# Attention and mixture kernel on one core: one store of the parts, interleaved fills, the maxima's rows through GpSimd's queue, and products on TensorE that nothing reads

## What was changed

- One store of all six parts a pair, without doubled parts (two stores for the first pair), in place of six.
- The fills read the products out of that scratch: six for a pair in place of two, and from the second pair on the rows of the three-part products and of the others are interleaved in the stack (every second row). The first pair is filled in halves of four heads, by SyncE's and ScalarE's queues, and the first scores wait for the first half alone.
- The maxima's rows go to the stack by GpSimd's queue instead of SyncE's.
- GpSimd cuts its slice of the experts' weights in the middle of the step, not near its start. On SyncE's queue stores of the first steps come ahead of the swapped mask, and the loads of x and mask ahead of the weights.
- TensorE runs fourteen products of 512 columns into `prob_banks`, which nothing reads: eleven ahead of the first scores, three behind their first quarter.

```diff
--- before.py
+++ after.py
@@ -57,7 +57,7 @@
 
 def build(nc, xc, mk, wqkvo, cols, rows, gate_w, ident, experts, expert_cols, out):
 
-    scratch = nc.dram_tensor("parts_scratch", (2, 2, QROWS, H * 2 * P), BF16, kind="Internal").ap()
+    scratch = nc.dram_tensor("parts_scratch", (2, 10 * DK, H * 2 * P), BF16, kind="Internal").ap()
 
     routing = nc.dram_tensor("routing_scratch", (E, B * P), F32, kind="Internal").ap()
 
@@ -191,6 +191,7 @@
         s_part1 = sem("s_part1")
         s_parts = sem("s_parts")
         s_scratch = sems("s_scratch", 2)
+        s_half_stack = sem("s_half_stack")
         s_stack = sems("s_stack", STACK_RING)
 
         s_score = sem("s_score")
@@ -285,7 +286,7 @@
 
         def stored(k):
 
-            return 96 * (k // 2 + 1)
+            return 16 * (k // 2 + 1) + (16 if k % 2 == 0 else 0)
 
         def act_of(n):
             return act_last[:] if n % TILES == TILES - 1 else act[:, n % Z_RING]
@@ -298,12 +299,28 @@
 
             return x.bitcast(BF16).rearrange("p g (n two) -> p g n two", two=2)[:, :, :, 1]
 
-        def rows_of(k, g):
-            return stack[64 * g:64 * g + QROWS, k % STACK_RING].rearrange("r w h t -> r w (h t)")
-
-        def products_of(k, g):
-            heads = slice(g * GROUP * 2 * P, (g + 1) * GROUP * 2 * P)
-            return scratch[k % 2, :, :, heads].rearrange("w r x -> r w x")
+        def products(k, g, n, half=slice(0, GROUP)):
+
+
+            apart_qk = (2 * PARTS - n) * DK
+            heads = slice((g * GROUP + half.start) * 2 * P, (g * GROUP + half.stop) * 2 * P)
+            src = scratch[k % 2, 0:2 * apart_qk].rearrange("(w r) x -> r w x", w=2)[0:n * DK, :, heads]
+            if k == 0:
+                row = 64 * g + {3: 0, 2: 3 * DK, 1: 5 * DK}[n]
+                rows_n = slice(row, row + n * DK)
+            else:
+                row = 64 * g + {3: 0, 2: 1, 1: 1 + 4 * DK}[n]
+                rows_n = slice(row, row + 2 * n * DK - 1, 2)
+            return stack[rows_n, k % STACK_RING, :, half].rearrange("r w h t -> r w (h t)"), src
+
+        def fill_first(eng, g):
+
+            eng.wait_ge(s_pad_k, 2)
+            eng.wait_ge(s_scratch[0], stored(0))
+            for half, done in (slice(0, G), s_half_stack), (slice(G, GROUP), s_stack[0]):
+                for n in (3, 2, 1):
+                    dst, src = products(0, g, n, half)
+                    eng.dma_start(dst, src).then_inc(done, 16)
 
         block = ctx.enter_context(nc.Block())
 
@@ -322,41 +339,34 @@
 
             def store_parts(k):
                 if k >= 2:
-                    sp.wait_ge(s_stack[(k - 2) % STACK_RING], 32 * ((k - 2) // STACK_RING + 1))
-
-                for w in (1, 0):
-                    sp.wait_ge(s_parts, k + 2 if k else 2 - w)
-                    row = 0
-                    for n in (3, 2, 1):
-
-                        parts = qk_parts[:, k % 2, 2 * PARTS - n:] if w else qk_parts[:, k % 2, 0:n]
-                        sp.dma_start(scratch[k % 2, w, row * DK:(row + n) * DK].rearrange("(n d) (h t) -> (d h) n t",
-                                                                                         d=DK, h=H), parts)\
-                            .then_inc(s_scratch[k % 2], 16)
-                        row += n
+                    if k == 2:
+                        sp.wait_ge(s_half_stack, 96)
+                    sp.wait_ge(s_stack[(k - 2) % STACK_RING], 96 * ((k - 2) // STACK_RING + 1))
+
+                for m, n in ((PARTS, 2 * PARTS), (0, PARTS)) if k == 0 else ((0, 2 * PARTS),):
+                    sp.wait_ge(s_parts, k + 2 if n - m > PARTS else 1 if m else 2)
+                    sp.dma_start(scratch[k % 2, m * DK:n * DK].rearrange("(n d) (h t) -> (d h) n t", d=DK, h=H),
+                                 qk_parts[:, k % 2, m:n]).then_inc(s_scratch[k % 2], 16)
 
             def fill_stack(k):
+                if k == 0:
+
+                    fill_first(sp, 0)
+                    return
                 if k < STACK_RING:
                     sp.wait_ge(s_pad_k, 2 * k + 2)
                 sp.wait_ge(s_scratch[k % 2], stored(k))
                 need(sp, s_shifted, 4 * (k - STACK_RING + 1))
-
-                for g in range(1 if k == 0 else 2):
-                    sp.dma_start(rows_of(k, g), products_of(k, g)).then_inc(s_stack[k % STACK_RING], 16)
+                for n in (3, 2, 1):
+                    for g in range(2):
+                        dst, src = products(k, g, n)
+                        sp.dma_start(dst, src).then_inc(s_stack[k % STACK_RING], 16)
 
             def swap_mask(k):
                 sp.wait_ge(s_mask, k + 1)
                 for a in (0, 64):
                     sp.dma_start(mask_swap[a:a + 64, k % MASK_RING], mask_add[64 - a:128 - a, k % MASK_RING])\
                         .then_inc(s_swap[k % MASK_RING], 16)
-
-            def fill_max_rows(b):
-                sp.wait_ge(s_c_t_sb, b + 1)
-                t = slice(b % 2 * P, b % 2 * P + P)
-                for g in range(2):
-                    row, part = 64 * g + QROWS, PARTS * GROUP * g
-                    sp.dma_start(stack[row:row + PARTS, b // 2 % STACK_RING, 0, :, t],
-                                 max_t[part:part + PARTS * GROUP, b % 2, :]).then_inc(s_c_row[b % 2], 16)
 
             def load_weights(k):
                 need(sp, s_wlo, k - 1)
@@ -382,24 +392,19 @@
             load_x(2)
 
             for j in range(FIRST_STEP, LAST_STEP + 1):
-                if batch_exists(2 * j + 1):
-                    fill_max_rows(2 * j + 1)
                 if pair_exists(j + 2):
                     fill_stack(j + 2)
+                if j < -1 and pair_exists(j + 3):
+                    store_parts(j + 3)
                 if pair_exists(j + 3):
                     swap_mask(j + 3)
-                if j >= 0 and j + 5 < PAIRS:
+                if 3 <= j + 5 < PAIRS:
                     load_x(j + 5)
+                if 2 <= j + 5 < PAIRS:
                     load_mask(j + 5)
                 for k in WEIGHTS_AT.get(j + 1, ()):
                     load_weights(k)
-                if batch_exists(2 * j + 2):
-                    fill_max_rows(2 * j + 2)
-                if j < 0 and 3 <= j + 5:
-                    load_x(j + 5)
-                if j < 0 and 2 <= j + 5:
-                    load_mask(j + 5)
-                if pair_exists(j + 3):
+                if j >= -1 and pair_exists(j + 3):
                     store_parts(j + 3)
 
             def fill_rows(n):
@@ -494,6 +499,14 @@
                 c = slice(k * WSLICE, (k + 1) * WSLICE)
                 pool.tensor_tensor(we_lo[:, :, c], we_in[:, k % 2], we_hi[:, :, c], ALU.subtract).then_inc(s_wlo, 1)
 
+            def fill_max_rows(b):
+                pool.wait_ge(s_c_t_sb, b + 1)
+                t = slice(b % 2 * P, b % 2 * P + P)
+                for g in range(2):
+                    row, part = 64 * g + QROWS, PARTS * GROUP * g
+                    pool.dma_start(stack[row:row + PARTS, b // 2 % STACK_RING, 0, :, t],
+                                 max_t[part:part + PARTS * GROUP, b % 2, :]).then_inc(s_c_row[b % 2], 16)
+
             pool.memset(half[:], -0.5).then_inc(s_half, 1)
             pool.memset(v_one[:], 0.0).then_inc(s_pad_v, 1)
             pool.wait_ge(s_pad_v, 1)
@@ -512,13 +525,17 @@
                 if j == FIRST_STEP + 1:
                     pool.wait_ge(s_first, N_FIRST)
                     pool.tensor_copy(ident_bf[:], ident_sb[:]).then_inc(s_ident, 1)
-                for k in weights[0:1]:
-                    cut_weights(k)
+                if batch_exists(2 * j + 1):
+                    fill_max_rows(2 * j + 1)
                 if 3 <= j + 4 < PAIRS:
                     bias_x(j + 4)
                 if pair_exists(j + 4):
                     scale1(j + 4)
                     normalise1(j + 4)
+                if batch_exists(2 * j + 2):
+                    fill_max_rows(2 * j + 2)
+                for k in weights[0:1]:
+                    cut_weights(k)
                 if pair_exists(j + 3):
                     cut_qk2(j + 3)
                 if j == FIRST_STEP + 2:
@@ -642,9 +659,7 @@
 
             for j in range(FIRST_STEP, LAST_STEP + 1):
                 if j == FIRST_STEP + 3:
-                    act_e.wait_ge(s_pad_k, 2)
-                    act_e.wait_ge(s_scratch[0], stored(0))
-                    act_e.dma_start(rows_of(0, 1), products_of(0, 1)).then_inc(s_stack[0], 16)
+                    fill_first(act_e, 1)
                 if pair_exists(j - 2):
                     copy_attn_t(j - 2)
                 if pair_exists(j + 1):
@@ -1076,8 +1091,10 @@
 
             def scores(b, h):
                 k = b // 2
-                if b % 2 == 0 and h == 0:
-                    pe.wait_ge(s_stack[k % STACK_RING], 32 * (k // STACK_RING + 1))
+                if b == 0 and h == 0:
+                    pe.wait_ge(s_half_stack, 96)
+                elif b == 0 or b % 2 == 0 and h == 0:
```

(11 more changed lines are left out.)

## The computation

```python
x = x + tanh(g_xattn) * attention(layernorm(x), ctx, ctx, mask)
x = x + tanh(g_ffn) * ffn(layernorm(x))

def attention(query, key_in, value, mask):
    q = split_heads(query @ w_q.T + b_q)     # 16 heads, 8 columns each
    k = split_heads(key_in @ w_k.T + b_k)
    v = split_heads(value @ w_v.T + b_v)
    scores = where(mask == 0, -1e9, einsum('bhqd,bhkd->bhqk', q, k) / sqrt(8))
    out = einsum('bhqk,bhkd->bhqd', softmax(scores), v)
    return merge_heads(out) @ w_out.T + b_out

def ffn(x):                                   # E = 8 experts, HID = 176, top 2
    scores = softmax(x @ gate_w.T)
    rw = top2_weights(scores, scores + gate_b)
    h = silu((x @ w1[e] + b1[e]) * (x @ w3[e] + b3[e]))
    return sum_e rw[e] * (h @ w2[e] + b2[e]) + shared_expert(x)
```

## Where the time went without the edit

| what | value |
|---|---|
| median of 3 runs | 281.91 us (280.54 to 284.0) |
| time of the profiled execution | 282.41 us |
| its span in the trace | 280.6 us |
| mean granted clock of TensorE | 0.944 |
| TensorE busy (matmul) | 227.3 us, 81% |
| VectorE busy | 189.8 us, 68% |
| ScalarE busy | 167.4 us, 60% |
| GpSimd busy | 145.4 us, 52% |
| DMA packets, bytes | 34685, 34.10 MB |
| fills `stack<-parts_scratch`, issue to landing, median | 6.0 us |
| stores `parts_scratch<-qk_parts`, issue to landing, median | 2.9 to 3.1 us |
| loads `we_in<-experts`, issue to landing, median | 6.5 us |

### Its profile

One profiled execution on the slowest core, in us unless ns is written; L12 is line 12 of the kernel. 1 busy time (PEld: TensorE's weight loads), 2 busy tenths in 40 slices (PEclk: granted clock), 3 DMA queues, 4 the chain that ended last, 5 costly groups with the idle time before them and its releaser, 6 DMA issues. The chain is left out here.

```text
span 280.6 us, 5827 instructions
## 1 busy us (share of the span) xinstructions
PE 227.3 (81%) x2024; PEld 160.1 (57%) x2024; DVE 189.8 (68%) x388; ACT 167.4 (60%) x317; POOL 145.4 (52%) x177
## 2 busy tenths in 40 slices
PE   0726786969897988788878895987899899999963
PEld 0313353545665645455656673855678688878841
DVE  6465659384997877585546344579967877689971
ACT  2210154645674775457747255887679788988860
POOL 5884142432756362305328455555548676767650
PEclk9999999797999999799968689999999999999995
DMA  7478979696969769102423122203354255324501
GB/s 230 113 185 222 205 211 243 143 231 160 222 145 202 140 163 183 27 2 56 103 56 89 45 79 75 76 0 110 100 138 114 53 141 171 89 75 108 122 0 37
DMA packets 34685, 34.10 MB, mean 122 GB/s; under 512 B 4512, under 2 KB 27296, under 8 KB 34656
## 3 DMA queue, kind: packets, MB, share of 16 engines
q1 hardware_dynamic: 34048, 32.95, 48.4%
q10 hardware_dynamic: 608, 0.79, 1.0%
HBM read 25.07 MB, written 7.41 MB: 116 GB/s over the span
## 5 line engine op out<-in xcount | busy, mean ns | idle before, releaser
L540 POOL TENSOR_TENSOR hid_lo<-xin,hid_hi 128x512 fp32r<-128x512 f32 x50 | 74.0, 1484 | 47.9 <-ACT hid_hi L719 47.7
L806 DVE TENSOR_REDUCE neg_max<-score_banks 128x8 f32<-128x1024 f32 x32 | 39.0, 1219 | 19.7 <-PE score_banks L1083 19.5
L985 DVE SCALAR_TENSOR_TENSOR xin<-act,ecols_sb,weight_rows 128x512 f32<-128x512 f32 x44 | 43.2, 982 | 7.5 <-ACT act L714 3.8
L969 DVE SCALAR_TENSOR_TENSOR stack<-score_banks,ecols_sb,stack 128x512 f32<-128x512 f32 (+1 forms) x35 | 26.1, 747 | 21.9 <-PE score_banks L1240 11.6
L592 ACT ACTIVATE probs<-prob_banks 128x1024 f32<-128x1024 f32 x32 | 32.5, 1015 | 12.9 <-PE prob_banks L1096 12.9
L719 ACT ACTIVATE hid_hi<-xin 128x512 fp32r<-128x512 f32 x52 | 32.5, 624 | 9.0 <-DVE xin L985 9.0
L707 ACT ACTIVATE stack<-prob_banks,ecols_sb 128x512 f32<-128x512 f32 x32 | 21.9, 684 | 16.6 <-PE prob_banks L1240 16.5
L714 ACT ACTIVATE act<-stack 128x512 f32<-128x512 f32 x48 | 30.0, 626 | 1.9 <-ACT weight_t L634 1.2
L495 POOL TENSOR_TENSOR we_lo<-we_in,we_hi 128x624 fp32r<-128x624 f32 x8 | 12.1, 1509 | 30.8 <-ACT we_hi L624 30.8
L1250 PE MATMUL bank<-hid_hi,we_hi 128*128 128x512 f32 x52 | 22.2, 426 | 4.2 <-ACT y_t L724 2.8
L1256 PE MATMUL bank<-hid_lo,we_hi 128*128 128x512 f32 x52 | 21.6, 416 | 2.1 <-POOL hid_lo L540 1.6
(11 more groups left out here) (143 smaller groups left out, 567.5 us busy)
## 6 DMA issues: line engine op xcount, KB each, us to landing
stack<-parts_scratch SPq DMA_DIRECT2D x15, 384.0 KB, 6.0
weight_rows<-routing_scratch SPq DMA_DIRECT2D x16, 256.0 KB, 3.6
parts_scratch<-qk_parts SPq DMA_DIRECT2D x16, 192.0 KB, 2.9
we_in<-experts SPq DMA_DIRECT2D x7, 312.0 KB, 6.5
xin<-xc SPq DMA_DIRECT2D x8, 256.0 KB, 4.9
mask_in<-mk SPq DMA_DIRECT2D x8, 256.0 KB, 5.2
parts_scratch<-qk_parts SPq DMA_DIRECT2D x16, 128.0 KB, 3.1
weight_rows<-routing_scratch SPq DMA_DIRECT2D x8, 224.0 KB, 3.1
```

What stands on the lines that cost most here:

```text
L540: pool.tensor_tensor(hid_lo[:, n % HID_RING], hid[:, n % HID_SLOTS], hid_hi[:, n % HID_RING], ALU.subtract).then_inc(s_hid_lo, 1)
L806: dve.tensor_reduce(neg_max[:, b % 2, :, 0, G * h:G * h + G], score_banks[:, :, :].rearrange("p g (h k) -> p g h k", h=G), AX.X, ALU.max, ...
L969: dve.scalar_tensor_tensor(z[0:i, k], z1_bank[k][0:i], ecols_sb[0:i, 0, m:m + 1], z3[0:i, k], ALU.add, ALU.mult).then_inc(s_z, 1)
L985: dve.scalar_tensor_tensor(hid[:, k], act_of(n), ecols_sb[:, 2, m:m + 1], rows_m, ALU.add, ALU.mult).then_inc(s_hid, 1)
```

## Forecast, written ahead of the run

It took TensorE's order of work in the attention, stretched by DMA, as the chain: 2 + 2.5 + 5.5 + 1.1 + 2 - 1.5 = 11.6 us off 281.9 gives 270.3 us, 264 to 278 in 8 of 10 cases.

## Timing with the edit

Run time went up by 1.9%.

The changed kernel took 287.76 us (median of 4 runs, 285.9 to 287.97) against 281.73 us before: a ratio of 1.019, 95% interval 1.0113 to 1.0267. It is slower, by about 5 us, where 270.3 us and a gain were forecast. Single executions of one kernel differ by a few per cent, so each ratio in this document compares the faster executions of a kernel with the faster ones of the kernel before, run again beside it, and is not the quotient of the two medians. The two traces are of executions of 282.41 us and 285.9 us, so they show 3.5 us of the difference.

A forecast was written before the change was run, and what follows sets the result against it.

The forecast's parts named there:

- First scores 2 us sooner: Start of the attention: fewer stores and half of the fill ahead of the first scores, an estimated 2 us earlier.
- The unread products give 2.5 us by the fast rate: First quarters of scores: eleven unread products in the 6.78 us idle make TensorE arrive busy; 2.5 us off 18.9 us.
- Waits for the maxima's rows, 5.5 us of 9.2 off: Attention: on GpSimd's own queue the rows no longer stand behind a slice of weights; 5.5 us off six waits.
- 1.1 us for the wait for a later stack: Attention, at another step: TensorE's wait for a stack goes, as stores carry half the bytes; 1.1 us off.
- 2 us for fewer slow stretches: Attention: TensorE runs slowly for some us after a long wait; fewer such stretches take 2 us off.
- 1.5 us back for GpSimd's order: GpSimd's program: two DMAs issued a batch in its own order, and later cuts of weights and parts; 1.5 us lost.
- VectorE keeps a step from falling under 11.6 us: Attention steps: VectorE, nine tenths busy around 75 us, keeps a step from falling much under 11.6 us.
- The way to the other side: GpSimd's slow or held issues make every batch's maxima 1 us late: sixteen cost 16 us, near 292 us; over 2% slower 0.06.

## Review

### Why the prediction was wrong

**The main cause.** The step of the prediction that failed is its one small cost, 1.5 us for the new work in GpSimd's program order. The change did win time elsewhere, and that order gave it back in two places. The larger one: the last batch's maxima's rows were issued 3.4 us after they were ready, behind a cut of the experts' weights and a normalisation, and took up to 5.4 us to land beside SyncE's burst of routing rows, which the kernel before had issued behind them, on the same queue. TensorE stood still 5.2 us and then ran at the slow rate; the stretch from the last quarter of scores to the first products of the mixture took 18.0 us instead of 10.4. With those rows alone on SyncE's queue it took 10.45 us, and the ratio to the kernel before fell from 1.019 to 0.981; of the 9.9 us between the two traces 7.5 us lie in this stretch and 2.0 us in the mixture, for which no cause was found. With only the order on GpSimd changed, so that the rows go ahead of the last cut, the stretch was 10.7 us and the ratio 0.989.

**The second cause.** The cut of the weights, put in the middle of GpSimd's step, ran beside VectorE's cast of the parts: 1.96 us instead of 0.43 us, 7.6 us more over five casts. TensorE's wait for VectorE's maxima rose from 5.7 to 15.5 us. With the cut put early again the wait was 5.1 us and the ratio 0.998; with it right behind the cut of the parts, 9.4 us and 1.005. Less than the wait was won, as waits for fills and for the rows took part of its place: by the ratios 4 to 6 us with the last batch's rows still late, and about 2.4 us with those rows in time, which is within the intervals (in the traces the last quarter of scores came 1.8 us sooner). With both causes removed the kernel took 273.0 us, a ratio of 0.973 (0.962 to 0.983): two thirds of the forecast gain of 4.1%, within the forecast range of 264 to 278 us.

**Point by point.**

- *First scores 2 us sooner.* They came 1.35 us sooner (21.29 us against 22.64). Right in kind, a little large. The reason given, that a quarter of the stores stand ahead of them, was misread: it is all six parts of the first pair, in two stores in place of six, and half the bytes.
- *The unread products give 2.5 us by the fast rate.* Wrong. Eleven of them took 3.25 us, and the masks and first scores behind them ran at 0.40 us for eight products; but the scores at 23.35 us and all to 36.45 us took 0.61 us, as they had. TensorE waited 2.62 us ahead of the first scores, and then in gaps of 0.3 to 1.1 us for VectorE's maxima. The granted clock is 0.58 from 20 to 40 us, for the most part the lower of its two levels, 1.2 and 2.4 GHz. At the second batch pair (33.95 us before, 33.14 us after) the lead was 0.8 us, less than at the first scores. Without the products the time was not told apart from the changed kernel's (ratio 1.011, 0.996 to 1.027, against 1.019, 1.011 to 1.027).
- *Waits for the maxima's rows, 5.5 us of 9.2 off.* Up to 120 us it was more: one wait of 0.2 us was left. The term was right for fifteen batches and missed the sixteenth, where the neighbours in GpSimd's program and in the DMA queues are others than in the steps before.
- *1.1 us for the wait for a later stack, 2 us for fewer slow stretches.* The second wait for a stack was gone. Of the quarters from 45 us to the last, three ran their scores slowly before (0.53 to 0.61 us) and one after; what that gave was not measured by itself, and the stop of 5.2 us brought a slow stretch of its own.
- *1.5 us back for GpSimd's order.* This is the step that failed. It stood as one small sum, not worked out. It was 7.6 us at the last batch, and 2 to 6 us in the steps by the cast (ratio 1.019 to 0.998 or 1.005, and 0.981 to 0.973 with the rows in time; the intervals reach 0.5 to 1.8% to either side).
- *VectorE keeps a step from falling under 11.6 us.* It named the limit and did not follow it: VectorE's own work had grown by 1.5 us in five steps. The six steps from the third batch to the fifteenth took 12.1 to 13.6 us each and 77.3 us together, against 78.0 us before, so nearly all that the shorter waits for DMA won in them was spent. With the cut early and the last rows in time they took 73.7 us.
- *The way to the other side* was that GpSimd's issues are held behind its arithmetic, so that every batch's maxima come 1 us late, 16 us in all. The mechanism was the right one; it hit one batch for 5.2 us and the slow rate behind it, and spared fifteen.

**How the collision works, as far as it was shown.** In the changed kernel and in the one with the two cuts swapped, the VectorE operation that meets the cut of the weights ends within 0.3 us of it: the cast (0.43 us alone, 1.96 us beside it) or two subtractions of 16 columns (0.38 us alone, 1.58 us beside it). A reduction that reads PSUM is not lengthened (1.22 us, also where it runs beside GpSimd's cut of the parts, and never over 1.23 us). The Trainium skill, "SBUF — State Buffer", section "Who interferes with whom", has a rule for this: VectorE and GpSimd share a pair of SBUF ports as an exclusive lock; a cast in a mode that uses both of VectorE's ports contends for it with GpSimd, as does an operation with two SBUF inputs with a GpSimd instruction that reads SBUF, and whoever issues first has it for the whole instruction, while the other is blocked. These traces agree in which operations are lengthened and in when they end; in the step shown the cast begins 0.15 us ahead of the cut by the records, so that the records do not show it as the second. In which mode the cast ran, and the port itself, were not measured.

### What to carry to other kernels

Moving an operation within an engine's program moves it against its neighbours on the other engines, so read, at the new place, which operation of VectorE runs in those microseconds, and whether it stands ahead of something that TensorE waits for. Work given to an engine with an in-order program must be followed through every step of its kind, the last one above all: there what stands ahead of it in the program, and what else is in the DMA queues, differ from the steady state, and two late transfers of 6 KB cost their wait and a slow stretch of TensorE behind it. Two transfers that one queue issues in program order lose that order when one of them moves to another queue, so look for what it may now stand behind.

### What was unexpected of the hardware

- A stop of 5.2 us of TensorE cost 7.6 us. After it the 32 products of values took 1.93 us, against 1.08 us, and the granted clock was 0.53 from 130 to 140 us. In the kernel before, after each of two stops of 2.6 us there came, 0.5 to 1.5 us later, the same slow rate for 3 to 4 us.
- The records of the granted clock and the durations did not always agree: in the kernel before the granted clock reads 1.00 from 20 to 40 us while eight products took 0.61 us as late as 38 us, the duration that goes with a granted clock of 0.50 in the changed kernel (30 to 40 us). The Trainium skill, "TensorE: Matmul & The Clock Gate", section "Seeing it yourself", warns that such events have been seen to be unreliable on trn2; this trace agrees. The durations were used here.
- The DMAs of the maxima's rows, 6 KB each, took 1.7 us to 5.4 us to land (median 2.6 us) on GpSimd's queue; the longest was the one that was issued just behind the start of SyncE's burst.
